# An adaptive layer norm block with attention and a routed feed-forward: rows turned ahead of the modulation and modulated by columns

### Which function is being tuned?

```python
mod = (silu(c) @ wmod).reshape(4, 6, 1, -1)                # c: (4, 256), wmod: (256, 1536)
sa, ca, ga, sb, cb, gb = (mod[:, i] for i in range(6))
ga = (2 * (ga >= 0) - 1) * maximum(abs(ga), 0.25)          # gb alike
h = layernorm(x, axis=-1) * (1 + ca) + sa                  # x: (4, 512, 256), f32
# attention block: qkv of rmsnorm(h) * attn_norm_w, 32 heads of 8, rope,
# causal softmax inside blocks of 128 tokens, output projection, residual on h,
# then rmsnorm * ffn_norm_w and a gated MLP of 512, residual
x = x + ga * attention_block(h)
h = layernorm(x, axis=-1) * (1 + cb) + sb
x = x + gb * feed_forward(h)                               # 704 wide, router of 8 experts, top 2, LoRA per expert
```

### What was edited?

The normalised rows are turned on TensorE before the modulation; scale and shift are formed as columns (one per 128 features) in place of rows, and ACT and DVE apply them to the turned tiles, each to one tile of 128 features. The same operation with the columns times the norm's weight gives n_t. h is turned back by TensorE for its statistics and its residual, and ACT copies it to on-chip memory. The statistics and the root go block by block. The row of gates leaves the stretch ahead of the projections: its two matmuls stand behind the first query transposes and behind the second scores, and its loads stand behind those of the projections' weights. The first stack of keys stands between the first two scores, the keys' parts are made ahead of the queries', the copy of the gates moves behind the first spreading of values, and the dummy matmuls (keep_warm) have new counts.

```diff
-MOD_SCALE, MOD_SHIFT, MOD_G, TURNED, WARM, N_T, QK_0, K_FIRST, V_BANK, ACC, T_BANK = 0, 4, 1, 0, 2, 3, 4, 2, 6, 6, 7
+MOD_FIRST, MOD_G, TURNED, WARM, N_T, H_BANK, QK_0, K_FIRST, V_BANK, ACC, T_BANK = 5, 4, 0, 2, (3, 7), (6, 0), 4, 2, 6, 6, 7
 X_T, ROUTE, LORA_A, Y_BANK, Z_BANK, PICK_BANK = ((6, 6), (1, 4)), 5, 7, (6, 7), (7, 0), (6, 7)
...
-QUERIES_T = ((N_T, 0), (TURNED, 0))
+QUERIES_T = ((N_T[0], 0), (TURNED, 0))
 KEYS_T = ((T_BANK, 0), (WARM, 0)), ((TURNED, D), (WARM, 0))
-WARM_STEPS = (14, 4)
-IDLE, IDLE_STEPS = (2, 3, 3), (3, 4, 3)
+WARM_STEPS = (12, 3, 9)
+IDLE, IDLE_STEPS = (3, 3), (4, 3)
 TURNED_IDLE, TURNED_STEPS = 1, 3
...
         mod_cols = sb("mod_cols", [P, 2 * KT])
+        first_cols = sb("first_cols", [P, 4, KT])
         stats = sb("stats", [P, 4, NB, 6])
...
+        h_t = n2_t[:]
         proj = y[:].rearrange("p b d -> p (b d)")
...
         rstd_ready = [signal(f"rstd_ready{i}") for i in range(4)]
-        h_done, nt_ready, n_copied = signal("h_done"), signal("nt_ready"), signal("n_copied")
+        xhat_done, xhat_turned, first_ready = signal("xhat_done"), signal("xhat_turned"), signal("first_ready")
+        first_set, h_ready, h_copied = signal("first_set"), signal("h_ready"), signal("h_copied")
+        ht_done, n_copied = [signal(f"ht_done{kt}") for kt in range(KT)], [signal(f"n_copied{kt}") for kt in range(KT)]
...
                 sp.dma_start(wm_a[:, kt], wmod_a[:, kt]).then_inc(mod_a_loaded[kt], 16)
+            sp.dma_start(w_qk[:], wqk).then_inc(qk_loaded, 16)
+            sp.dma_start(w_v[:], wv).then_inc(v_loaded, 16)
             for kt in range(KT):
                 sp.dma_start(wm_b[:, kt, 0:2 * D], wmod_b[:, kt, 0:2 * D]).then_inc(gates_loaded[kt], 16)
-            sp.dma_start(w_qk[:], wqk).then_inc(qk_loaded, 16)
-            sp.dma_start(w_v[:], wv).then_inc(v_loaded, 16)
             sp.dma_start(wm_b[:, :, 2 * D:], wmod_b[:, :, 2 * D:]).then_inc(cols_loaded, 16)
...
             nc.gpsimd.memset(minus_half[:], -0.5).then_inc(pool_set, 1)
+            nc.gpsimd.memset(v_wide[:], 0.0).then_inc(pool_set, 1)
             pool.wait_ge(pool_set, 1)
...
             nc.gpsimd.memset(k_st_t[:, :, :, MROW:KS].bitcast(F32), 1.0).then_inc(pool_set, 1)
-            nc.gpsimd.memset(v_wide[:], 0.0).then_inc(pool_set, 1)
             pad = sum(ON_CHIP["bg"])
...
             nc.gpsimd.tensor_tensor(select[:, 2:4], head[:, 0:4:2], head[:, 1:4:2], ALU.add).then_inc(selected, 1)
-            inverse_root(1, 0, NB, 1)
+            for b in range(NB):
+                inverse_root(1, b, 1, b + 1)
...
             nc.gpsimd.tensor_scalar(gate_sign[:], gates[:], 0.0, 0.5, ALU.is_ge, ALU.subtract).then_inc(gate_steps, 1)
-            pool.wait_ge(gate_steps, 1)
-            nc.gpsimd.tensor_tensor(gate_abs[:], gate_sign[:], gates[:], ALU.mult).then_inc(gate_steps, 1)
...
+                pool.wait_ge(gate_steps, 1)
+                nc.gpsimd.tensor_tensor(gate_abs[:], gate_sign[:], gates[:], ALU.mult).then_inc(gate_steps, 1)
                 pool.wait_ge(gate_steps, 2)
...
-            def rope_highs():
-                act.wait_ge(rope_done, 1)
-                for tile, src, places in ((q_st_t, rope_a[:, 0, 0:D], slice(0, 2)), (k_st_t, rope_a[:, 0, D:], slice(0, 3, 2))):
-                    to = tile[:, 0, :, 0:MROW].rearrange("p g (t r) -> p g t r", t=PARTS)[:, :, places]
-                    nc.scalar.copy(to, src.rearrange("p (g r) -> p g r", r=32).unsqueeze(2)
-                                   .broadcast_to([P, GROUPS, 2, 32])).then_inc(hi_done, 1)
+            def rope_high(tile, done, first, places):
+                act.wait_ge(done, 1)
+                to = tile[:, 0, :, 0:MROW].rearrange("p g (t r) -> p g t r", t=PARTS)[:, :, places]
+                nc.scalar.copy(to, rope_a[:, 0, first:first + D].rearrange("p (g r) -> p g r", r=32).unsqueeze(2)
+                               .broadcast_to([P, GROUPS, 2, 32])).then_inc(hi_done, 1)
...
                 act.wait_ge(v_ready, NB)
-                act.wait_ge(rstd_ready[1], 1)
+                act.wait_ge(rstd_ready[1], b + 1)
...
-            act.wait_ge(nt_ready, 1)
-            for kt in range(KT):
-                nc.scalar.activation(n_t[:, kt], bank[:, N_T, kt * T:(kt + 1) * T], ACT.Identity,
-                                     scale=con("attn_w")[:, kt:kt + 1]).then_inc(n_copied, 1)
-            act.wait_ge(mod_ready, 3)
-            nc.scalar.copy(gates[:].rearrange("p g d -> p (g d)"), bank[:, MOD_G, :]).then_inc(gates_copied, 1)
+            act.wait_ge(xhat_turned, 1)
+            for i, (to, done) in enumerate(((h_t, ht_done), (n_t, n_copied))):
+                act.wait_ge(first_set, 2 * (i + 1))
+                nc.scalar.activation(to[:, 0], bank[:, N_T[0], 0:T], ACT.Identity, scale=first_cols[:, 2 * i, 0:1],
+                                     bias=first_cols[:, 2 * i + 1, 0:1]).then_inc(done[0], 1)
+            for b in range(NB):
+                act.wait_ge(var_ready[1], b + 1)
+                nc.scalar.copy(h[:, b], bank[:, H_BANK[b], 0:D]).then_inc(h_copied, 1)
             act.wait_ge(qk_ready, 3)
-            act.wait_ge(rstd_ready[1], 1)
+            act.wait_ge(rstd_ready[1], NB)
             nc.scalar.activation(proj, bank[:, QK_0 + 1, :], ACT.Identity, scale=rstd[:, 1, 1:2]).then_inc(proj_copied, 1)
+            act.wait_ge(k_turned, 1)
             act.wait_ge(rope_done, 1)
-            act.wait_ge(k_turned, 1)
             nc.scalar.copy(key_copy, keys_t(0, 1)).then_inc(key_copied, 1)
+            rope_high(k_st_t, k_rope_done, D, slice(0, 3, 2))
             queries_copied()
-            rope_highs()
+            rope_high(q_st_t, rope_done, 0, slice(0, 2))
             keys_split(0)
             values_spread(0, (0,))
+            act.wait_ge(mod_ready, 1)
+            nc.scalar.copy(gates[:].rearrange("p g d -> p (g d)"), bank[:, MOD_G, :]).then_inc(gates_copied, 1)
             queries_spread(0)
...
             for b in range(NB):
-                n = step(normalised(xhat[:, b], x_sb[:, b], 0, b))
-            after(n)
-            dve.wait_ge(mod_ready, 1)
+                normalised(xhat[:, b], x_sb[:, b], 0, b).then_inc(xhat_done, 1)
+            def first_columns():
+                dve.wait_ge(first_ready, 1)
+                scale, shift = bank[:, MOD_FIRST, 0:KT], bank[:, MOD_FIRST, KT:2 * KT]
+                nc.vector.tensor_scalar(first_cols[:, 0], scale, 1.0, None, ALU.add).then_inc(first_set, 1)
+                nc.vector.tensor_copy(first_cols[:, 1], shift).then_inc(first_set, 1)
+                nc.vector.scalar_tensor_tensor(first_cols[:, 2], scale, 1.0, con("attn_w"), ALU.add, ALU.mult)\
+                    .then_inc(first_set, 1)
+                nc.vector.tensor_tensor(first_cols[:, 3], shift, con("attn_w"), ALU.mult).then_inc(first_set, 1)
+            first_columns()
+            dve.wait_ge(xhat_turned, 1)
+            for i, (to, done) in enumerate(((h_t, ht_done), (n_t, n_copied))):
+                dve.wait_ge(first_set, 2 * (i + 1))
+                nc.vector.tensor_scalar(to[:, 1], bank[:, N_T[1], 0:T], first_cols[:, 2 * i, 1:2],
+                                        first_cols[:, 2 * i + 1, 1:2], ALU.mult, ALU.add).then_inc(done[1], 1)
             for b in range(NB):
-                n = step(nc.vector.scalar_tensor_tensor(h[:, b], bank[:, MOD_SCALE, 0:D], 1.0, xhat[:, b], ALU.add, ALU.mult))
-            dve.wait_ge(mod_ready, 2)
-            for b in range(NB):
-                after(n - NB + 1 + b)
-                nc.vector.tensor_tensor(h[:, b], h[:, b], bank[:, MOD_SHIFT, 0:D], ALU.add).then_inc(h_done, 1)
-            for b in range(NB):
-                dve.wait_ge(h_done, b + 1)
-                n = mean_and_var(1, b, h[:, b])
-            after(n)
-            mean_squares(1, 0, NB)
+                dve.wait_ge(h_ready, b + 1)
+                after(mean_and_var(1, b, bank[:, H_BANK[b], 0:D]))
+                mean_squares(1, b, 1)
...
-                for i, (tile, cols, at) in enumerate(((q_st_t, slice(0, D), 64), (k_st_t, slice(D, 2 * D), 32))):
+                for i, (tile, cols, at) in enumerate(((k_st_t, slice(D, 2 * D), 32), (q_st_t, slice(0, D), 64))):
                     dve.wait_ge(hi_done, i + 1)
...
+            pe.wait_ge(const_loaded, 16)
+            for b in range(NB):
+                pe.wait_ge(xhat_done, b + 1)
+                for kt in range(KT):
+                    last = nc.tensor.transpose(bank[:, N_T[kt], b * P:(b + 1) * P], xhat[:, b, kt * P:(kt + 1) * P], ident)
+            last.then_inc(xhat_turned, 1)
+            keep_warm(WARM, WARM_STEPS[1])
             pe.wait_ge(cond_ready, 1)
...
                 pe.wait_ge(mod_a_loaded[kt], 16)
-                for i, to in ((1, MOD_SCALE), (0, MOD_SHIFT)):
-                    last = matmul(bank[:, to, 0:D], act_c[:, kt:kt + 1].broadcast_to([P, P]), wm_a[:, kt, i * D:(i + 1) * D],
-                                  start=kt == 0, stop=kt == KT - 1)
-                    if kt == KT - 1:
```

(43 more changed lines are left out.)

### What did one profiled run look like?

The page is one execution under the profiler, slowest core; times in us unless marked ns, Lnnn a source line. Parts: engine busy times, 40 slices in busy tenths (PEclk is TensorE's granted clock), DMA queues, the critical chain, the costliest instruction groups (busy, mean ns, idle before and its releaser), DMA issues.

```text
span 96.7 us, 2319 instructions; the slowest of 8 cores (95.8 to 96.7 us)
## 1 busy us (share of the span) xinstructions
PE 87.9 (91%) x894; PEld 76.5 (79%) x894; DVE 67.0 (69%) x159; ACT 54.0 (56%) x105; POOL 46.1 (48%) x79
## 2 busy tenths in 40 slices
PE   3995999969999998999999999979999999999960
PEld 3993779654875867879898898869997999998850
DVE  1059929699868299883445595759879789888630
ACT  5070140828799999707713526887147876876000
POOL 1039020699499929998967994399100000000000
PEclk9999999999999999999999999999999999999999
DMA  2779898999998100000000000000000000000003
GB/s 36 229 208 344 238 253 291 306 340 296 332 324 274 52 4 10 0 7 3 0 0 0 7 0 0 0 0 0 7 0 0 0 0 0 7 0 0 3 0 108
DMA packets 3931, 8.90 MB, mean 92 GB/s; under 512 B 720, under 2 KB 1616, under 8 KB 3792
## 3 DMA queue, kind: packets, MB, share of 16 engines
q1 hardware_dynamic: 3920, 8.75, 29.7%
HBM read 8.49 MB, written 0.26 MB: 90 GB/s over the span
## 4 chain that ended last, share of the span: by engine, by line
PE 49%; DVE 21%; POOL 8%; DMA 7%; issue 7%; ACT 3%; SPq 1%; DVEq 1%; ACTq 0%
DMA wm_a<-in_wmod_a 7%; DVE v_wide L930 7%; DVE k_split L936 5%; PE bank L1143 5%; PE bank L1123 4%; PE bank L1077 4%; PE bank L986 3%; PE bank L1028 3%; POOL rstd L365 3%; PE bank L1308 3%; PE bank L1310 3%; PE bank L1309 3%; PE bank L1101 2%; PE bank L1184 2%; PE bank L1059 2%
## 5 line engine op out<-in xcount | busy, mean ns | idle before, releaser
L374 POOL TENSOR_TENSOR w_lo<-w_raw,w_hi 128x128 fp32r<-128x128 f32 x38 | 16.3, 466 | 2.3 <-ACT w_hi L474 1.8
L986 PE MATMUL bank<-ones_wide 128*128 128x128 f32 x68 | 11.2, 323 | 1.5 <-DVE ones_wide L685 1.5
L986 PEld LDWEIGHTS bank<-ones_wide 128*128 128x128 f32 x68 | 10.3, 234 | 1.8 <-DVE ones_wide L685 1.5
L365 POOL TENSOR_TENSOR rstd<-var_eps,minus_half 128x1 f32<-128x1 f32 (+1 forms) x6 | 5.1, 858 | 13.1 <-DVE var_eps L666 8.1
L770 DVE TENSOR_REDUCE q_st_t<-bank 128x8 fp32r<-128x1024 f32 x8 | 9.4, 1215 | 0.4 <-PE bank L1101 0.4
L625 ACT CAST k_split<-v_wide 128x256 fp32r<-128x256 f32 (+1 forms) x16 | 6.5, 407 | 5.2 <-DVE v_wide L930 5.2
L930 DVE TENSOR_TENSOR v_wide<-v_wide,bank 128x256 f32<-128x256 f32 (+1 forms) x18 | 7.4, 420 | 1.6 <-ACT v_wide L618 0.3
L526 ACT ACTIVATE prob<-bank 128x768 f32<-128x768 f32 x8 | 6.3, 810 | 3.5 <-PE bank L1123 3.4
L1257 PEld LDWEIGHTS bank<-n_t,w_up 128*128 128x128 f32 x64 | 7.5, 192 | 0.5 <-issue 0.3
L1257 PE MATMUL bank<-n_t,w_up 128*128 128x128 f32 x64 | 7.8, 277 | 0.0
L474 ACT CAST w_hi<-w_raw 128x768 fp32r<-128x768 f32 (+2 forms) x6 | 7.0, 1191 | 0.9 <-POOL w_raw L428 0.9
(11 more groups left out here) (180 smaller groups left out, 245.4 us busy)
## 6 DMA issues: line engine op xcount, KB each, us to landing
w_up<-in_wup SPq DMA_DIRECT2D x1, 1024.0 KB, 17.0
w_raw<-in_wsplit SPq DMA_DIRECT2D x1, 896.0 KB, 12.0
w_raw<-in_wsplit SPq DMA_DIRECT2D x1, 768.0 KB, 13.6
w_raw<-in_wsplit SPq DMA_DIRECT2D x1, 640.0 KB, 14.3
wm_a<-in_wmod_a SPq DMA_DIRECT2D x2, 256.0 KB, 5.3
wm_b<-in_wmod_b SPq DMA_DIRECT2D x2, 256.0 KB, 7.1
w_qk<-in_wqk SPq DMA_DIRECT2D x1, 512.0 KB, 8.0
wm_b<-in_wmod_b SPq DMA_DIRECT2D x1, 512.0 KB, 10.2
```

Of the source, the lines that this page charges most:

```text
L365: nc.gpsimd.tensor_tensor(rstd[:, norm, first:first + count], var_eps[:, norm, first:first + count], minus_half[:, 0:count], ALU.pow).then ...
L374: last = nc.gpsimd.tensor_tensor(w_lo[:, cols], w_raw[:, cols], w_hi[:, cols].bitcast(F32), ALU.subtract)
L986: matmul(bank[:, where, 0:P], idle, idle, start=True, stop=True)
```

### How long did it take before?

| what | value |
|---|---|
| median of 3 runs | 98.83 us (98.71 to 99.38) |
| the profiled execution's own time | 98.53 us |
| span of its slowest core (core 4; all: 95.8 to 96.7) | 96.7 us |
| PE, DVE, ACT, POOL busy | 87.9, 67.0, 54.0, 46.1 us |
| chain of waits, by engine | PE 49%, DVE 21%, POOL 8%, DMA 7%, ACT 3% |
| both row maxima of the first unit on DVE | 20.38 to 22.72 us |
| first row maxima of the second unit on DVE | from 23.31 us |
| TensorE's granted clock | full in all 40 slices |

### What happened to the run time?

Slower: a run takes 1.6% more time than it did.

The changed kernel takes 1.0159 times as long as the one before (95% interval 1.011 to 1.0209): executions of 100.19 and 100.60 us against a median of 98.78 of the kernel before. Two more, of 103.84 and 109.26 us, had cores with a fallen granted clock and are not in the ratio.

A forecast was written before the change was run, and what follows sets the result against it. One path handed between engines was taken as the bound, with statistics of h replacing the gates on it. First maxima 0.5 to 0.8 earlier, mostly given back before 27, summed to about -0.2: 98.6 us, range 97.6 to 99.7.

The forecast's parts named there:

- The front: Before attention: statistics of h near 12.1, 1.0 later; first rotation near 14.15, 0.3 earlier; first maxima 0.5 to 0.8 earlier.
- The middle: First to third maxima: gates' copy (0.59) ahead of spreading queries (0.35 idle); most gain given back before 27.
- The named way to the other side: Values, gate row and gate copy delay third maxima over 1 us: 99.9 us; chance of over 1% slower 0.22.
- Nothing behind gives it back: Behind the third maxima, in the slow case: no later work recovers their delay of over 1 us; 99.9 us.
- GpSimd's idle time: GpSimd's gate steps start later, and its later idle time was expected to take that up; no size given.

### Why was the prediction wrong?

Forecast were 98.6 us, in a range of 97.6 to 99.7, and half the chance on a time within 1%; the kernel came out at 1.0159 times the one before, about 100.4 us. The main cause of the measured slowdown is a wait: TensorE may not mask the second pair of maxima until ScalarE has copied the gates, and the change put that copy behind the second values and their spreading. With this one copy moved forward, and nothing else, the ratio fell from 1.0159 to 1.0063 and the mean span of undisturbed cores (those with a mean granted clock of 0.99 or more) from 97.76 to 96.62 us. Between two kernels with the new columns declared last, measured each against the kernel before of its own group, the same move took the excess from 1.69 to 0.46.

- **The front.** Forecast: statistics of h near 12.1, the first rotation near 14.15 and 0.3 earlier. On the core that was read they came at 12.14 and 14.06 (14.45 before). Over the undisturbed cores of the profiled executions the rotation starts at 14.20 against 14.18, since the core of before that was read was a late one: no gain. What holds it there was not named in the forecast, though its start of 12.1 fits it by chance: the columns were ready at 9.77 and not near 10.5, and then 9 dummy matmuls took 2.12 us, while the modulated tiles were ready about 1 us before these end. With 4 of them the rotation came at 13.05 on average and the undisturbed cores ended 1.02 earlier, but that kernel was slower as a whole (106.78 us), with cores at a clock of 0.80 to 0.84 in each execution. The first maxima, forecast 0.5 to 0.8 earlier, came 0.65 earlier on average.
- **The middle, the step that failed.** Forecast: "most of the gain is given back before 27: sum about -0.2", with the copy priced at its own 0.59 against 0.35 of idle time ahead of the spreading of the queries. The forecast says that the third maxima wait for the copy, but its sum prices the copy for ScalarE and puts no time to that wait of TensorE. The masks waited from the end of the second values (22.05) through 0.75 of spreading and 0.59 of copying, until 23.48, with TensorE idle for 1.20 of it. On average over the undisturbed cores a lead of 0.65 us at the first maxima turned into a lag of 1.67 at the third: 2.3 us given back in place of most of 0.5 to 0.8. The named way to the other side had this right in the main (third maxima held back by over 1 us, nothing behind gives it back, 99.9 us); it had TensorE dry from 24 to 28, where the idle time lay ahead of 23.5, and slower by over 1% had only a chance of 0.22.
- **Nothing behind gives it back.** The last maxima start 1.04 later on average (36.86 to 37.90), and the gate and up matmuls 1.05 later. Where dummies in the same place held the masks back further (by 0.82 on core 0, counted from the first rotation), the mean span grew by 0.81.
- **GpSimd's idle time was to take up its later gate steps.** It ends the scaling of the MLP's down weights at 36.4 instead of 33.9, which uses up the 1.79 us that it had idle there, and its next work starts 0.70 later; TensorE's gate and up matmuls are later by the same amount on that core (65.6 to 66.3), so whether this costs anything of its own stays open.
- **Placement, not foreseen.** The new tile of 32 bytes moved all later tiles. Matmuls that stream from the queries' tile then step every 0.118 instead of 0.113 us, 0.3 us over one stretch. Such a shift alone in the kernel before gave the longer stretch, a mean span 0.14 longer and a ratio of 1.002 (0.9992 to 1.0047), an interval that holds no loss too; taking it out of the kernel with the copy moved took the ratio from 1.0063 to 1.0026 and the excess of the mean span from 0.72 to 0.46.
- **A pause of VectorE, not foreseen.** Ahead of the last of its steps v_wide in the feed-forward VectorE waits 0.41 us for nothing that the profile shows, on the chain of every core with an undisturbed clock in all six profiled kernels with the change; in the two without it the same place takes 0.04. These 0.37 are most of the 0.46 that is left with the copy moved and the columns last. Why it pauses there stays open.
- **The clock, not foreseen.** Behind TensorE's 1.2 us of idle time the granted clock of single cores fell to 0.50 for up to 13 us, one of eight in the profiled execution, though all eight had the idle stretch. That core ends at 102.0 us beside others at 97.4 to 98.1. With the stretch empty 7 of 8 executions had a core at a mean clock of 0.985 or less, with dummies in it none of 4, with the copy moved 1 of 8, with the columns last as well 2 of 13, and of the kernel before 5 of 38. So an idle stretch there makes the falls frequent; it is neither enough for one, as the seven other cores show, nor needed, as one core fell at 10 us in a kernel with the copy moved. Part of the 1.6% is theirs: in the executions of 100.60 and 100.19 us the slowest span is that of a core at 0.979, 0.8 and 0.2 us above the slowest undisturbed core, so about 0.5 us by that estimate.

In spans of undisturbed cores the loss is 1.86 if the kernel before of a later group is taken (95.90 to 97.76), and 1.47 against the eight spans of its one profiled execution of the same group (96.29). The parts, taken within groups, are 1.23 for the wait for the copy (1.14 between groups), 0.14 to 0.26 for placement and 0.37 for VectorE's pause; about 0.1 stays open.

### What carries over to other kernels?

Price a moved operation by what waits for it on every engine, not by its own duration: here 0.59 us of copying cost 1.1 to 1.2, because it went behind a wait of its own engine for another result, while the engine that needed it had nothing else to do. In an ordered program, put a short copy that releases another engine at the first place where its input is ready. When a change adds even a small tile, declare it last, so that a comparison isn't mixed with a shift of all the others (0.14 to 0.26 us here), and look at every core's clock when a tuned path gets a new idle stretch.

### What did the hardware show that was not expected?

- A shift of 32 bytes in on-chip memory changed the median of matmuls that stream 128x256 from 276 to 280 ns and their step from 0.113 to 0.118 us, on all eight cores, and where the change's tile was declared last the 276 ns were back.
- The granted clock takes a value of 0.81 on pairs of cores under steady work (cores 2 and 3, from 16 us on, with TensorE busy for 28.11 of 29 us), as well as 0.50 on single cores, mostly behind the idle stretch.
- VectorE paused for 0.41 us, with nothing in the profile that it waited for, at one place of its program in all six kernels with the change, and 0.04 in the two without.
- Normalising x by VectorE took 2.38 us for two operations while GpSimd cleared a tile, and 0.76 once that clearing stood earlier, a step of the change that its description leaves out. Before:

```profile
7.25 1.81 POOL L381 MEMSET v_wide<- 128x2048 f32 x1
7.26 2.38 DVE L678 TENSOR_SCALAR xhat<-x_sb,mean_var,rstd 128x256 f32<-128x256 f32 x2 [0.90 <-POOL rstd L365]
```

After:

```profile
0.76 1.81 POOL L382 MEMSET v_wide<- 128x2048 f32 x1
...
6.12 0.76 DVE L685 TENSOR_SCALAR xhat<-x_sb,mean_var,rstd 128x256 f32<-128x256 f32 x2 [0.90 <-POOL rstd L369]
```

The Trainium skill, "SBUF — State Buffer", section "Who interferes with whom", says that the two engines share a pair of ports which one of them holds for a whole instruction while the other is blocked. The trace agrees: the 1.6 us that went are close to the 1.81 of the clearing. It was off the critical path in the kernel before, as the modulation's weights landed at 9.00.
